# Head attention with numerators and denominators from one product, the division at the end of a trip, and two buffers for masked keys and cast queries

**Profile.** How to read it: one execution, slowest core, us unless ns; L and a number is a source line. 1 busy time by engine, 2 the same in 40 slices (tenths; PEclk the granted TensorE clock), 3 DMA queues, 4 the chain that set the end, 5 groups by cost and what they waited for, 6 DMA issues and landing times. The chain is left out here.

```text
span 6410.7 us, 126831 instructions
## 1 busy us (share of the span) xinstructions
PE 5549.0 (87%) x46005; PEld 3283.8 (51%) x46005; DVE 3373.6 (53%) x4109; ACT 3372.2 (53%) x5089; POOL 2511.9 (39%) x1721
## 2 busy tenths in 40 slices
PE   6876888888887998998898998998898998778998
PEld 2432555555544654553444554653445775445776
DVE  4557999999945554553444554553552112553112
ACT  4545888888834553554444553554343434443443
POOL 1223999999924542660224642561320000000000
PEclk8997999999998999999999999999998999998999
DMA  0002010111111110110001110110000000000000
GB/s 40 1 0 79 29 33 29 33 30 32 30 42 35 40 32 20 46 40 0 1 0 34 41 33 20 41 44 27 1 0 7 0 0 0 0 0 0 0 0 13
DMA packets 119694, 137.07 MB, mean 21 GB/s; under 512 B 31712, under 2 KB 85088, under 8 KB 118240
## 3 DMA queue, kind: packets, MB, share of 16 engines
q1 hardware_dynamic: 119520, 134.75, 7.5%
HBM read 46.55 MB, written 12.58 MB: 9 GB/s over the span
## 5 line engine op out<-in xcount | busy, mean ns | idle before, releaser
L2367 POOL TENSOR_TENSOR arena<-arena,wbig 128x1024 f32<-128x1024 f32 x512 | 1192.1, 2484 | 106.6 <-DMA wbig<-scratch_b 100.4
L2354 DVE TENSOR_TENSOR_SCAN arena<-banks,arena 128x1024 f32<-128x1024 f32 x512 | 1140.4, 2278 | 68.4 <-ACT banks L2298 51.3
L768 POOL TENSOR_TENSOR X<-X,Z 128x1536 f32<-128x1536 f32 x2 | 9.5, 4758 | 1583.0 <-ACTq L761 1583.0
L601 DVE TENSOR_REDUCE arena<-banks 128x4 f32<-128x1024 f32 (+1 forms) x384 | 401.7, 1046 | 433.0 <-PE banks L435 305.3
L989 ACT ACTIVATE arena<-banks,wbig 128x512 f32<-128x512 f32 x512 | 350.3, 688 | 514.8 <-PE banks L946 504.3
L1511 POOL TENSOR_TENSOR arena<-arena 128x512 f32<-128x512 f32 x256 | 354.6, 1385 | 594.8 <-DMA arena<-arena 594.8
L2298 ACT ACTIVATE banks<-banks 128x1020 f32<-128x1020 f32 x512 | 518.1, 1012 | 108.8 <-PE banks L2219 101.4
L1021 DVE SCALAR_TENSOR_TENSOR arena<-banks,arena 128x128 f32<-128x128 f32 x512 | 144.1, 344 | 818.7 <-PE banks L930 818.7
L2303 ACT COPY arena<-banks 128x1024 f32<-128x1024 f32 x512 | 520.8, 1017 | 50.3 <-POOL arena L2367 29.7
L547 ACT ACTIVATE Y<-banks 128x2048 f32<-128x2048 f32 x192 | 305.7, 1592 | 408.8 <-PE banks L471 311.6
L930 PEld LDWEIGHTS banks<-wbig,arena 128*128 128x128 f32 x4096 | 475.0, 192 | 53.6 <-issue 53.6
(11 more groups left out here) (301 smaller groups left out, 10729.2 us busy)
## 6 DMA issues: line engine op xcount, KB each, us to landing
arena<-arena SPq DMA_DIRECT2D x1024, 64.0 KB, 2.0
wbig<-scratch_d SPq DMA_DIRECT2D x512, 16.0 KB, 1.7
wbig<-scratch_b SPq DMA_DIRECT2D x64, 128.0 KB, 2.2
wbig<-scratch_c SPq DMA_DIRECT2D x64, 128.0 KB, 2.1
arena<-Z SPq DMA_DIRECT2D x64, 128.0 KB, 2.1
wbig<-in_l_ffn SPq DMA_DIRECT2D x1, 4185.0 KB, 12.9
X<-in_x SPq DMA_DIRECT2D x2, 2048.0 KB, 14.6
wbig<-in_l_ffn SPq DMA_DIRECT2D x1, 3879.5 KB, 11.8
```

The costliest lines, as they stand in the source:

```text
L601: dve.tensor_reduce(to, mbank[:, :, :, 0:keys], AX_X, ALU.max).then_inc(dve_m.sem, 1)
L2354: dve.tensor_tensor_scan(own, line(decay_bank[n % 2]), own, 0.0, ALU.mult, ALU.add)\
L2367: pool.tensor_tensor(four(h[par][:, m * 1024:m * 1024 + 1024]), four(us[n % 2]), Bs[par].unsqueeze(1).to_broadcast([128, 4, SEQ]), ALU.mult)\
```

**Old kernel.**

- median of 3 runs: 6409.55 us (6407.12 to 6434.0)
- the profiled execution: 6412.5 us, span 6410.7 us
- PE, weight load: 5549.0 us busy (87%), 3283.8 us (51%)
- DVE, ACT, POOL: 53%, 53%, 39%
- exponentials of the three attention stages (L547): from 149.6 us to 4832.0 us, 192 in all, 305.7 us busy
- granted PE clock between 200 and 300 us, and between 3100 and 3200 us: 1.00, 1.00

**Task.**

```python
# one attention layer, per sequence and head (t, s are tokens, d is one of 8 features)
S[t, s] = q[t] . k[s] * 8 ** -0.5          # causal layers: s <= t only
P       = exp(S - rowmax(S))
o[t, d] = sum_s P[t, s] v[s, d] / sum_s P[t, s]
x       = x + concat_heads(o + bv) @ Wo + bo      # bv, bo: only in l1_attn_a
# the order: l0_attn_a (with an SSM and an MLP behind), l0_ffn, attn_b, l0_ffn, l1_attn_a,
#            l1_ffn, l1_attn_b, l1_ffn; each is x = x + layer(layernorm(x))
```

**Change tried.** The tile of values gets a second use: each head's block of 16 columns holds its 8 values and 8 columns of ones, so one product gives numerators and denominators, eight rows apart; the output is kept in two tensors, one for each pair of head slots. DVE copies the bank to `raw`, ACT takes logarithm and exponential of `raw` later in the trip than before, a DMA moves the reciprocals eight partitions down, and DVE multiplies after the eighth maximum of the trip. Masked keys and cast queries have two buffers. The output projection is two products per tile, and the value bias goes through it once, in a small stage of its own.

```diff
-    act_s = Steps(k, "exponentials", ["e0", "ln", "recip", "e1", "shift1", "e2", "e3"], BATCH + 1)
+    act_s = Steps(k, "exponentials", ["e0", "e1", "shift1", "ln", "recip", "e2", "e3"], BATCH + 1)
-    recip = k.arena.take(SEQ)
-    km = slots(k.arena.take_bf16(4 * SEQ))
-    qb = k.arena.take_bf16(SEQ)
+    km = [slots(k.arena.take_bf16(4 * SEQ)), slots(k.wbig[:, WBIG - 5 * TILE:WBIG - 4 * TILE].bitcast(BF16))]
+    qb = [k.arena.take_bf16(SEQ), k.wbig[:, WBIG - 3 * TILE - SEQ // 2:WBIG - 3 * TILE].bitcast(BF16)]
+    raw, recip, moved_to = (k.wbig[:, WBIG - n * TILE:WBIG - (n - 1) * TILE] for n in (1, 2, 3))
...
+    def own_columns(par, j):
+        return vm[par][:, :, j, :].rearrange("p c (g r) -> p c g r", g=4)
...  # PE, values
                 if s == 0:
                     pe.wait_ge(pool_s.sem, pool_s.at(i, "vm"))
-                    pe.wait_ge(dve_o.sem, dve_o.before(i, last_out))
+                    pe.wait_ge(dve_o.sem, dve_o.at(i, "raw"))
                 for u in range(2):
                     j = 2 * jj + u
                     for g in range(4):
-                        pe.matmul(obank[rows(g), first:SEQ], vm[par][:, c, j, rows(g)], prob[s % 2][:, g, u, first:SEQ],
-                                  start=(s == 0 and u == 0), stop=True, skip_group_check=True)
-                    for g in range(4):
-                        last = pe.matmul(obank[rows(g), SEQ + first:2 * SEQ], k.c["slot_ones"][:, rows(j)],
-                                         prob[s % 2][:, g, u, first:SEQ], start=False, stop=True,
+                        last = pe.matmul(obank[rows(g), jj * SEQ + first:(jj + 1) * SEQ], vm[par][:, c, j, rows(g)],
+                                         prob[s % 2][:, g, u, first:SEQ], start=(s == 0 and u == 0), stop=True,
                                          skip_group_check=True)
...  # ACT
+            def logarithm(b):
+                act.wait_ge(dve_o.sem, dve_o.at(b + 1, "raw"))
+                act.wait_ge(dve_o.sem, dve_o.at(b, "out"))
+                act.activation(recip, raw, ACT.Ln, scale=k.c["sum_row"], bias=k.c["head_row"]).then_inc(act_s.sem, 1)
             def reciprocal(b):
-                act.wait_ge(pe_s.sem, pe_s.at(b + 1, "late"))
-                act.wait_ge(dve_o.sem, dve_o.before(b, "out"))
-                act.activation(recip, obank[:, SEQ:2 * SEQ], ACT.Ln).then_inc(act_s.sem, 1)
                 act.wait_ge(act_s.sem, act_s.at(b + 1, "ln"))
                 act.activation(recip, recip, ACT.Exp, scale=-1.0).then_inc(act_s.sem, 1)
             def trip(i, more, back):
                 exponential(i, 0)
+                exponential(i, 1)
+                shifts(i, 1)
                 if back:
+                    logarithm(i - 1)
                     reciprocal(i - 1)
-                exponential(i, 1)
-                shifts(i, 1)
                 exponential(i, 2)
...  # DVE
+            def heads_raw(b):
+                dve.wait_ge(pe_s.sem, pe_s.at(b + 1, "late"))
+                dve.wait_ge(dve_o.sem, dve_o.at(b, "out"))
+                dve.tensor_copy(raw, obank).then_inc(dve_o.sem, 1)
             def heads_out(b):
-                dve.wait_ge(act_s.sem, act_s.at(b + 1, "recip"))
-                to = out[:, bass.ds(b * SEQ, SEQ)]
-                dve.tensor_tensor(to, obank[:, 0:SEQ], recip, ALU.mult).then_inc(dve_o.sem, 1)
-                if bv is not None:
...
+                dve.wait_ge(moved.sem, moved.at(b * 16 + 16))
+                for jj in range(2):
+                    part = slice(jj * SEQ, (jj + 1) * SEQ)
+                    last = dve.tensor_tensor(outs[jj][:, bass.ds(b * SEQ, SEQ)], raw[:, part], moved_to[:, part],
+                                             ALU.mult)
+                last.then_inc(dve_o.sem, 1)
+            def trip(b, more):
+                if more:
+                    reduce(b + 1, 0)
+                heads_raw(b - 1)
+                if more:
+                    for n in range(1, 8):
+                        reduce(b + 1, n)
+                heads_out(b - 1)
...  # POOL
-                    pool.wait_ge(pe_m.sem, pe_m.before(b, "m7"))
-                    pool.tensor_copy(qb, queries).then_inc(pool_s.sem, 1)
-                    pool.tensor_tensor(km, spread(keys), mask, ALU.mult).then_inc(pool_s.sem, 1)
+                if not first:
+                    pool.wait_ge(pe_m.sem, pe_m.before(b - 1, "m7"))
+                pool.tensor_copy(qb[par], queries).then_inc(pool_s.sem, 1)
+                pool.tensor_tensor(km[par], spread(keys), mask, ALU.mult).then_inc(pool_s.sem, 1)
...  # SP
+            for b in range(BATCH):
+                sp.wait_ge(act_s.sem, act_s.at(b + 1, "recip"))
+                sp.wait_ge(dve_o.sem, dve_o.at(b, "out"))
+                sp.dma_start(moved_to[0:128 - HEAD_DIM, :], recip[HEAD_DIM:128, :]).then_inc(moved.sem, 16)
...
+def carried_bias_stage(k, name, parts, bias):
+            for n, (w, b) in enumerate(parts):
+                last = pe.matmul(k.psum[:, 0, 0:1], w, b, start=(n == 0), stop=(n == len(parts) - 1))
+            dve.tensor_tensor(bias, k.psum[:, 0, 0:1], bias, ALU.add).then_inc(done.sem, 1)
...  # the three stages alike, here attn_b
-        softmax_attention(k, f"attn{n}", k.H, w["wq"], w["wk"], w["wv"], True)
-        output_stage(k, f"o{n}", [(w["wo"], k.H, 0)], k.X, k.X)
+        softmax_attention(k, f"attn{n}", k.H, w["wq"], w["wk"], w["wv"], True, k.Z)
+        output_stage(k, f"o{n}", [(w["wo0"], k.H, 0), (w["wo1"], k.Z, 0)], k.X, k.X)
```

More of the change, by code:

```diff
@@ L372, in _, with attention_stage @@
                             .then_inc(pool_s.sem, 1)
-def attention_stage(k, name, q, kk, v, out, causal, scale, bv=None):
+def attention_stage(k, name, q, kk, v, outs, causal, scale):
     nc = k.nc
@@ L383, in attention_stage @@
     pe_s = Steps(k, "scores", ["s0", "late", "s1", "pv0", "s2", "pv1", "s3", "pv2"], BATCH + 1)
-    act_s = Steps(k, "exponentials", ["e0", "ln", "recip", "e1", "shift1", "e2", "e3"], BATCH + 1)
+    act_s = Steps(k, "exponentials", ["e0", "e1", "shift1", "ln", "recip", "e2", "e3"], BATCH + 1)
     act_t = Steps(k, "first_shifts", ["shift0"], BATCH)
     dve_m = Steps(k, "row_maxima", [f"r{n}" for n in range(8)], BATCH)
-    dve_o = Steps(k, "heads_out", ["out"] + (["bias"] if bv is not None else []), BATCH)
+    dve_o = Steps(k, "heads_out", ["raw", "out"], BATCH + 1)
+    moved = Count(k, "reciprocals_moved", 16 * BATCH)
     pool_s = Steps(k, "by_slot", ["qb", "km", "vm", "kf", "qm"], BATCH)
@@ L405, in attention_stage @@
     obank, tbank = k.psum[:, 6, :], [k.psum[:, 7, jj * SEQ:(jj + 1) * SEQ] for jj in range(2)]
-    cleared = Count(k, "cleared", 2)
-    last_out = "bias" if bv is not None else "out"
+    cleared = Count(k, "cleared", 3)
     def rows(g):
         return slice(32 * g, 32 * g + 32)
+    def own_columns(par, j):
+        return vm[par][:, :, j, :].rearrange("p c (g r) -> p c g r", g=4)
     def twice(mask):
@@ L419, in _, with look @@
                 s.prime(pe)
-            def look(b, n):
+            def look(b, par, n):
                 c, jj, a = looks[n]
@@ L430, in look @@
                     g = 2 * a + u
-                    last = pe.matmul(mbank[:, u, :, 0:keys], qb[rows(g), c * 128:(c + 1) * 128],
-                                     km[rows(g), 2 * jj:2 * jj + 2, 0:keys], start=True, stop=True)
+                    last = pe.matmul(mbank[:, u, :, 0:keys], qb[par][rows(g), c * 128:(c + 1) * 128],
+                                     km[par][rows(g), 2 * jj:2 * jj + 2, 0:keys], start=True, stop=True)
                 if causal:
@@ L496, in trip @@
                     if more:
-                        look(i + 1, 2 * s)
+                        look(i + 1, 1 - par, 2 * s)
                     if s == 0:
@@ L508, in trip @@
                     if more:
-                        look(i + 1, 2 * s + 1)
+                        look(i + 1, 1 - par, 2 * s + 1)
             for n in range(8):
-                look(0, n)
+                look(0, 0, n)
                 if n == 4:
@@ L575, in _ @@
             trip(BATCH - 1, False, True)
-            act_s.skip(act, BATCH, "e0")
+            act_s.skip(act, BATCH, "e0", "e1", "shift1")
+            logarithm(BATCH - 1)
             reciprocal(BATCH - 1)
-            act_s.skip(act, BATCH, "e1", "shift1", "e2", "e3")
+            act_s.skip(act, BATCH, "e2", "e3")
         @block.vector
@@ L586, in _ @@
             last.then_inc(cleared.sem, 1)
+            dve.wait_ge(cleared.sem, cleared.at(1))
+            for par in range(2):
+                for j in range(4):
+                    at = 16 * (j % 2) + HEAD_DIM
+                    last = dve.memset(own_columns(par, j)[:, :, :, at:at + HEAD_DIM], 1.0)
+            last.then_inc(cleared.sem, 1)
             for jj in range(2):
-                last = dve.memset(mx[jj], 0.0)
-            last.then_inc(cleared.sem, 1)
-            dve.wait_ge(cleared.sem, cleared.at(2))
+                dve.memset(mx[jj], 0.0)
```

(91 more changed lines are left out.)

**After the run.** New time over old: 0.9855, so faster.

The kernel after takes 6320.55 us (median of 4 runs, 6316.01 to 6330.56), the kernel before, on the same chip, 6409.44 us. The ratio is 0.9855, with a 95% interval of 0.9828 to 0.9882: 89 us less, faster by 1.45%. The profiled execution has a span of 6321.4 us, where that of before had 6410.7 us.

What follows compares the result with a forecast made beforehand. PE's list was taken to set the trip time, with the look banks close behind. Trips save 46 and 67 us, 113 us; about 33 us added leaves 80 us net: 6330 us, 8 times in 10 between 6285 and 6380 us.

Steps and rivals of the forecast that it cites:

- About 3.5 us of products leave a trip without a mask and 2.6 us a causal one: PE's list per trip: eight groups of products with ones go; of 3.5 and 2.6 us, about 2.2 and 1.5 us remain.
- The second buffers take away 1.2 us and 0.7 us per trip: Start of a trip: the second key buffer removes PE's wait for POOL, 1.2 us without a mask and 0.7 us causal.
- DVE's and ACT's new work gives back about 0.5 us without a mask: Within a trip: DVE's copy and multiplications and ACT's wider logarithm cost perhaps 0.5 us without a mask, almost nothing causal.
- All three stages together gain 113 us: Attention trips: 2.9 us for 16 trips without a mask, 46 us, and 2.1 us for 32 causal trips, 67 us.
- The end of a stage grows by about 3 us: Tail of each attention stage: copy, transfer and a longer division add about 3 us each.
- A second product for each tile of the projection: Output projection: a second product per tile adds about 6 us per stage, 18 us in three.
- Clearing and the bias stage add 6 us: Outside the trips: clearing and the bias stage add some 6 us.
- It ends slower if DVE's copy and multiplications each wait behind POOL's operations: Trips: these waits, with ACT's order holding up scores, cost some 4 us each, 6440 us; slower by over 0.5%: 0.03.

**Why the prediction was right.**

The prediction was 6330 us for a kernel that takes 6320.55 us. The main cause is what it named: PE works off its list in order and almost without a gap in these trips, and the products of the exponentials with blocks of ones were taken off that list. With as many products put back into the kernel after, each value product issued twice, the kernel took 6408.49 us, as long as before (ratio 1.0006, 0.9997 to 1.0016); a trip took 16.83 us instead of 14.28 us without a mask and 17.15 us instead of 15.68 us with the causal mask. (Trips are means of 15.) Point by point:

- *About 3.5 us of products leave a trip without a mask and 2.6 us a causal one, of which 2.2 and 1.5 us remain.* Right in mechanism and nearly so in size: 2.55 us remained without a mask (16.83 less 14.28 us) and 1.47 us in the second stage. What is lost without a mask is seen between the looks: before, a look followed the one ahead of it after 2.2 to 2.3 us when values stood between, 2.56 us when a transpose did too, and after 1.71 us when only scores did. Now, but for the one in which DVE copies the bank, all of these are 1.71 to 1.80 us: the shorter list meets the pace of one look and its maximum, which share one pair of banks. PE waits for maxima 11.0 us of the 100 us from 200 us on, and waited 4.0 us before. In the causal trips it waits for maxima 4.1 us of 100 us (from 4600 us on) and waited for none before; that is about 0.6 us a trip, and where the rest of the 1.1 us lost there went is not shown.

Four looks of the kernel before, with values between the first two, scores between the next two, values and a transpose between the last two; and what PE waits for in the kernel after, between 200 and 300 us (total, times, longest):

```profile
243.28 0.39 PE L431 MATMUL banks<-arena 32*128 32x512 bf16 x2 [0.25 <-DVE arena L601]
...
245.56 0.39 PE L431 MATMUL banks<-arena 32*128 32x512 bf16 x2
...
247.27 0.39 PE L431 MATMUL banks<-arena 32*128 32x512 bf16 x2 [0.25 <-DVE arena L601]
...
249.83 0.39 PE L431 MATMUL banks<-arena 32*128 32x512 bf16 x2
```

```profile
PE banks L434 <- DVE arena L611: 11.0, 35, 0.6
```

- *The second buffers take away 1.2 us and 0.7 us per trip.* Right: put into the kernel before alone, they took away 1.11 and 0.68 us, and the whole kernel became 0.44% faster, 28 us.
- *DVE's and ACT's new work gives back about 0.5 us without a mask and almost nothing in causal trips.* Right in kind: 0.34 us (16.83 us in the kernel after with each value product twice, 16.49 us in the kernel before with the second buffers), and 0.00 us in the second stage, whose trips were 17.15 us in both. Most of the 0.34 us is the copy ahead of the second maximum: the look behind it comes after 2.02 us, where it came after 1.72 us.
- *All three stages together gain 113 us.* Too little, 129.6 us from first to last exponential. The step that failed was to take both causal stages alike. In the third, DVE added the value bias in every trip of the kernel before, an operation that takes 353 ns by itself and 1696 ns while POOL makes the masked queries; PE waited up to 0.91 us for it ahead of the values. With that addition left out, the trips of the kernel before fell from 18.75 to 17.83 us, 15 trips 13.8 us. It is nowhere in the sum of the prediction, and accounts for most of the 16.6 us by which the gain was too small; nearly all the rest is the stage without a mask, which gained 49.8 us and not 46.
- *The end of a stage grows by about 3 us, for copy, transfer and a longer division.* Too little: the stretch from the last exponential to the projection's first result grew by 6.5, 5.2 and 5.7 us, 17.4 us for 9.

The end of the first causal stage after, in the timeline: copy, logarithm, exponential, transfer, division, projection, all one behind the other.

```profile
3305.20 0.69 DVE L616 COPY wbig<-banks 128x512 f32<-128x512 f32 x1 [1.18 <-PE banks L488]
3305.93 0.81 ACT L554 ACTIVATE wbig<-wbig,cst 128x512 f32<-128x512 f32 x1 [1.55 <-DVE wbig L616]
3306.77 0.63 ACT L558 ACTIVATE wbig<-wbig 128x512 f32<-128x512 f32 x1
3307.43 0.80 SPq L679 DMA_DIRECT2D wbig<-wbig  x1
3310.53 0.42 DVE L622 TENSOR_TENSOR H<-wbig 128x256 f32<-128x256 f32 x1 [4.64 <-DMA wbig<-wbig]
3310.87 0.42 DVE L622 TENSOR_TENSOR Z<-wbig 128x256 f32<-128x256 f32 x1
3312.11 2.07 PE L712 MATMUL banks<-H,wsmall 128*128 x2 [6.97 <-DVEq L56]
```

From the copy's start to that of the division it is 5.33 us, and 3.10 us of them are the transfer; before, the multiplication began 0.86 us after the logarithm. In the causal trips none of this shows, since it all fits beside PE's list. PE has been idle for 6.97 us when the projection begins, and its first products run at half clock, 1.2 GHz. Before, the granted clock was 0.50 there as well, from 3376 to 3378 us, behind an idle time of 2.17 us; it lasts longer now. The first result of the projection comes 3.93 us after its first product began, 2.23 us before: it takes two products instead of one, all at half clock. Busy time by engine and granted clock (the column behind POOL's, with 1.00 for 2.4 GHz) in two stretches of the kernel after, the end and the projection's beginning:

```profile
core 0: us, PE busy (x) PEld busy (x) DVE busy (x) ACT busy (x) POOL busy (x), PEclk, DMA share, GB/s
3305.20:3312.00 6.80, 0.00 (x0) 0.00 (x0) 1.45 (x3) 1.44 (x2) 0.00 (x0) 0.65 0.13 36
3312.00:3317.00 5.00, 4.89 (x6) 2.18 (x7) 0.69 (x1) 0.00 (x0) 0.00 (x0) 0.50 0.02 3
```

- *A second product for each tile of the projection costs about 6 us per stage, 18 us.* A little too much: 14.2 us. Two tiles behind the second stage went from 2.10 to 3.43 us. Four products now follow each other at 0.86 us, whereas the two of before had waited for DVE's additions in between, which the longer list hides; so the two more cost 1.33 us.
- *Clearing and the bias stage add 6 us.* A little too much: 1.5 and 3.0 us.
- *It ends slower if DVE's copy and multiplications each wait behind POOL's operations and ACT's order holds up the scores: 4 us per trip more, 6440 us.* This did not come: the copy took 0.69 us in all 48 trips, 42 times beside a copy of POOL's, and a multiplication 0.41 to 0.43 us. The figure does not add up either: 4 us in each of 48 trips are 192 us, which on top of 6330 us makes 6522 us.

Of 16.6 us of gain that the sum lacked, 3 us of cost that it lacked (36 us and not 33) and 4.2 us in parts with the same instructions take back 7; so the time came out 9 us below the predicted one. That it came so close is partly luck, since these misses offset each other. Of the 4.2 us, 1.7 us are a late effect of the change: in the norm behind the second stage's projection PE starts after 2.09 us idle, the granted clock is then 0.50 from 3332 to 3334 us, and its first six records take 4.51 us; before, after 2.06 us idle, the clock was 1.00 there and they took 2.81 us. The cause of the rest stays open.

On the bias addition: the Trainium skill, page "GPSIMD Engine Reference", § 1. Specifications, says that GpSimd shares its SBUF interfaces with VectorE, with contention for VectorE instructions in a two-port mode or with two SBUF inputs. The trace agrees that there is contention, 1696 ns beside POOL's product and 353 ns without; no run here shows which of the two kinds it is.

**What to carry to other kernels.**

Where one engine works off its list without a gap, time taken off the list is time taken off the trip, but only down to the next chain: here a product and a reduction that take turns on one pair of banks, 1.7 us a turn, kept 1 of 3.5 us, and new work in that chain cost another 0.3 us. Read the distances between the turns of that chain, not the busy shares, to see how much will remain. And look at every stage that the change runs in by itself, since an operation that only one of them has may cost as much as a term of the sum (here 0.92 us a trip), and sum up the serial work at each stage's end, where nothing hides it.

**What the runs showed of the hardware.**

- A DVE addition of a column to 128x256 fp32, SBUF to SBUF, took 353 ns alone and 1696 ns when POOL had a 128x1024 product under way; it ended 0.15 us after POOL's did (4657.12 and 4656.97 us). DVE's copy of 128x512 out of the banks took 0.69 us (0.691 to 0.693 us over 48 copies), although POOL copied 128x64 pieces beside 42 of them.
- The gains of buffers and products add to within 0.02 us per trip, whichever comes first, though both act through the same engine's list: the buffers take 1.11 us off a trip of the kernel before without a mask and 1.13 us off one of the kernel after.
- A transfer of 120 partitions by 2 KB from SBUF to SBUF, eight partitions away, took 3.1 us to land; a causal trip did not become longer by it (17.15 us with and without it, PE's list being equally long), and at the end of a stage it was 3.10 of the 5.33 us from copy to division.
